# Closing a mixture-of-experts layer in slot order: gate and output row travel with the token, the final norm is made per pair of experts

**Profile.** One profiled execution on the slowest core, in us unless ns is written; L12 is line 12 of the kernel. 1 busy time (PEld: TensorE's weight loads), 2 busy tenths in 40 slices (PEclk: granted clock), 3 DMA queues, 4 the chain that ended last, 5 costly groups with the idle time before them and its releaser, 6 DMA issues.

```text
span 633.6 us, 10105 instructions
## 1 busy us (share of the span) xinstructions
PE 496.7 (78%) x3486; PEld 335.1 (53%) x3486; DVE 308.4 (49%) x647; ACT 262.7 (41%) x804; POOL 82.1 (13%) x112
## 2 busy tenths in 40 slices
PE   2999999999996684950799999993791784499780
PEld 1874875866853442740476666672330764255450
DVE  0135765664757579972122222222699964022114
ACT  3347646656654320220444333441395022175530
POOL 2210300301200000006000000003340001200003
PEclk9999999999999898865799999997797795699986
DMA  8989000000200300006899999921697007389933
GB/s 282 361 329 340 2 2 0 0 0 1 67 2 0 134 0 0 1 1 215 286 377 379 374 381 335 328 72 50 208 369 269 0 20 254 112 315 374 366 124 91
DMA packets 66740, 108.00 MB, mean 170 GB/s; under 512 B 4096, under 2 KB 52888, under 8 KB 66704
## 3 DMA queue, kind: packets, MB, share of 16 engines
q1 hardware_dynamic: 64064, 100.32, 45.3%
q0 software_dynamic: 2640, 7.21, 3.4%
HBM read 97.69 MB, written 9.83 MB: 170 GB/s over the span
## 4 chain that ended last, share of the span: by engine, by line
PE 63%; DVE 21%; issue 5%; DMA 4%; ACT 3%; POOL 2%; SPq 0%; POOLq 0%; DVEq 0%; ACTq 0%
PE bank L884 15%; PE bank L666 13%; PE bank L906 9%; PE bank L778 5%; PE bank L684 5%; PE bank L920 5%; PE bank L657 3%; PE bank L792 3%; DVE arena L1278 2%; DVE arena L1662 2%; DVE arena L1334 2%; DVE S L1663 2%; DMA arena<-in_x_dram 2%; PE bank L864 2%; POOL xs L601 1%
## 5 line engine op out<-in xcount | busy, mean ns | idle before, releaser
L884 PE MATMUL bank<-arena 128*32 128x256 f32 x1600 | 96.6, 396 | 6.7 <-issue 3.8
L666 PE MATMUL bank<-arena 128*128 128x256 f32 (+1 forms) x360 | 85.7, 386 | 0.0
L1579 DVE STREAM_TRANSPOSE arena<-bank 128x512 f32<-128x512 f32 x50 | 35.6, 715 | 91.2 <-PE bank L884 83.4
L884 PEld LDWEIGHTS bank<-arena 128*32 128x32 f32 x1600 | 51.3, 114 | 48.6 <-issue 16.3
L778 PE MATMUL bank<-arena 128*128 128x256 f32 (+1 forms) x212 | 73.5, 495 | 3.0 <-ACT arena L1117 2.2
L666 PEld LDWEIGHTS bank<-arena 128*128 128x128 f32 (+1 forms) x360 | 67.1, 194 | 8.0
L684 PE MATMUL bank<-arena 128*128 128x512 f32 x144 | 67.6, 593 | 0.0
L906 PE MATMUL bank<-arena 128*128 128x256 f32 x272 | 61.7, 380 | 0.6 <-DVE arena L1588 0.6
L778 PEld LDWEIGHTS bank<-arena 128*128 128x128 f32 x212 | 40.2, 199 | 28.6 <-issue 20.7
L906 PEld LDWEIGHTS bank<-arena 128*128 128x128 f32 x272 | 50.3, 190 | 7.5 <-ACT arena L1186 1.0
L1173 ACT ACTIVATE arena<-bank,cur 128x128 f32<-128x128 f32 x34 | 13.7, 453 | 88.3 <-PE bank L864 88.3
(11 more groups left out here) (228 smaller groups left out, 670.1 us busy)
## 6 DMA issues: line engine op xcount, KB each, us to landing
arena<-in_L_ffn_W_dram SPq DMA_DIRECT2D x34, 1024.0 KB, 9.0
arena<-in_L_ffn_W_dram SPq DMA_DIRECT2D x16, 2048.0 KB, 12.8
arena<-in_x_dram SPq DMA_DIRECT2D x6, 2016.0 KB, 14.4
arena<-xs SPq DMA_DIRECT2D x25, 128.0 KB, 8.6
ys<-arena POOLq DMA_DIRECT2D x25, 128.0 KB, 5.4
xs<-zeros SPq DMA_DIRECT2D x1, 2176.0 KB, 18.7
arena<-in_L_ffn_b_dram SPq DMA_DIRECT2D x17, 128.0 KB, 10.1
xs<-zeros SPq DMA_DIRECT2D x1, 1664.0 KB, 20.1
```

Of the source, the lines that this page charges most:

```text
L666: ins = pe.matmul(b_conv[p % 2][:, 0:C], patchT[0:kn, p % 2, k, :], convT[0:kn, k, :], start=(k == 0), stop=(k == NCH - 1))
L884: ins = pe.matmul(dst[q * QD:(q + 1) * QD, g % 2 * 256:g % 2 * 256 + 256].rearrange("p (f n) -> p f n", n=QD), xTs[:, s, k, own], columns( ...
L1579: ins = dve.transpose(h_pre[:, :, :].rearrange("p f (a g n) -> p a g f n", a=2, g=2)[:, half], b_h[s % 2][half][:, :].rearrange("p (g f n) ...
```

**Starting point.**

| | before |
|---|---|
| time, median of 3 (lowest to highest) | 638.46 us (637.74 to 638.94) |
| time of the profiled execution | 636.15 us |
| its span | 633.6 us |
| mean granted TensorE clock | 0.899 of full |
| busy: TensorE / VectorE / ScalarE / GpSimd | 496.7 / 308.4 / 262.7 / 82.1 us |
| last chain by engine: PE, DVE, DMA, POOL | 63%, 21%, 4%, 2% |
| scatter to `xs1` (GpSimd's five issues begin) | 536.7 us |
| first up product of this layer | 547.6 us |
| last down product ends | 616.7 us |
| end of span less that | 16.9 us |

**Task.**

```python
def _L1_ffn_ref(x, Wg, bg, W1, b1, W2, b2):
    xf = x.reshape(-1, d)                      # 640 tokens of 256
    cap = -(-n_tok // n_exp)                   # 40
    score = jax.nn.softmax(xf @ Wg + bg, axis=-1)
    gate = jnp.max(score, axis=-1)
    idx = jnp.argmax(score, axis=-1)
    onehot = jax.nn.one_hot(idx, n_exp, dtype=jnp.int32)
    pos = jnp.sum((jnp.cumsum(onehot, axis=0) - 1) * onehot, axis=-1)
    keep = pos < cap
    safe_pos = jnp.where(keep, pos, cap - 1)
    buf = jnp.zeros((n_exp, cap, d), x.dtype).at[idx, safe_pos].add(jnp.where(keep[:, None], xf, 0.0))
    h = jax.nn.relu(jnp.einsum('ecd,edh->ech', buf, W1) + b1[:, None, :])
    y = jnp.einsum('ech,ehd->ecd', h, W2) + b2[:, None, :]
    out = y[idx, safe_pos] * gate[:, None]
    out = jnp.where(keep[:, None], out, 0.0)
    return out.reshape(x.shape)
...
h = _layernorm(h + _L1_ffn_ref(h, ...), axis=-1)      # this is the output
```

**Change tried.** A row now has 258 columns: 256 of the token, the gate, and the number of its output row. They are scattered together, and all eight pairs' rows are loaded right after the scatter, ahead of the biases. Before the expert tiles every token is normed as it is without its expert, and GpSimd stores these blocks to the output. For each pair, VectorE multiplies the output by the gate, adds the token, takes statistics, and norms it one pair later; GpSimd scatters the normed rows to the output by their numbers. Empty slots have a row number out of bounds and are skipped. The store to `ys1`, the gather and the closing loop over blocks are gone. (Cut: counts of constants and semaphores, `zeros` two columns wider, the same edit of `turn_x` to read `xrow1`, `y_taken` for `y_ready` where the PSUM output is waited for.)

```diff
-    xs1 = nc.dram_tensor("xs1", [E1 * SLOT + T * P, C], F32, kind="Internal").ap()
-    ys1 = nc.dram_tensor("ys1", [E1 * SLOT, C], F32, kind="Internal").ap()
+    CX = C + 2
+    xs1 = nc.dram_tensor("xs1", [E1 * SLOT + T * P, CX], F32, kind="Internal").ap()
+    out_rows = out.rearrange("b t c -> (b t) c")
...
-        hB = at(o, T * C, "p (t c) -> p t c", t=T)
-        squares = at(o, 2 * INNER); o += T * C
+        hB_rows = at(o, T * CX, "p (t c) -> p t c", t=T)
+        hB = hB_rows[:, :, 0:C]
+        squares = at(o, 2 * INNER); o += T * CX
...
+        xrow1 = at(o, NPAIR * CX, "p (j c) -> p j c", j=NPAIR); o += 2 * T * C
+        kept = at(o, T * C, "p (t c) -> p t c", t=T); o += T * C
...
                 sp.wait_ge(ff.scattered, ff.scatters * 16)
+                if ff is ff1:
+                    for j in range(count):
+                        sp.dma_start(xrow1[:, j, :], xs[j * P:(j + 1) * P, :]).then_inc(ff.x_loaded[j], 16)
                 for j in range(ahead):
-                    load_x(ff, j, j, xs)
+                    if ff is ff0:
+                        load_x(ff, j, j, xs)
                     weights(j, j)[2](j)
...
-            for t in range(T):
-                sp.wait_ge(rows_ready, N_OUT - T + t + 1)
-                sp.dma_start(out[:, t, :], hA[:, t, :]).then_inc(out_stored, 16)
-            sp.wait_ge(out_stored, 16 * T)
+            for s in range(SLOTS1):
+                sp.wait_ge(ff1.y_stored[s], NPAIR // SLOTS1 * 16)
...
+            pool.iota(zeros[:, C + 1:CX].bitcast(I32), [[1, 1]], base=B * T, channel_multiplier=0).then_inc(consts_made, 1)
+            pool.iota(row_id[:, :], [[1, T]], base=0, channel_multiplier=T).then_inc(consts_made, 1)
...
             for t in range(T):
                 pool.indirect_dma_start(xs1, bass.IndirectOffsetOnAxis(ap=slotu[:, 0, t:t + 1], axis=0),
-                                        hB[:, t, :], None).then_inc(ff1.scattered, 16)
-            store_tiles(ff1, ys1, NPAIR)
-            for t in range(T):
-                pool.indirect_dma_start(yg[:, 0, t, :], None, ys1,
-                                        bass.IndirectOffsetOnAxis(ap=gslotu[:, t:t + 1], axis=0)).then_inc(gathered[t], 16)
+                                        hB_rows[:, t, :], None).then_inc(ff1.scattered, 16)
+
+            pool.wait_ge(rows_ready, N_OUT)
+            for t in range(T):
+                pool.dma_start(out[:, t, :], kept[:, t, :]).then_inc(out_stored, 16)
+            pool.wait_ge(out_stored, 16 * T)
+            store_tiles(ff1, NPAIR, lambda j, s: pool.indirect_dma_start(
+                out_rows, bass.IndirectOffsetOnAxis(ap=xrow1[:, j, C + 1:CX].bitcast(U32), axis=0), y_sb[:, s, :], None,
+                bounds_check=B * T - 1, oob_is_err=False))
...
                     if left > 2:
                         x_copied(ff, j + 2, (s + 2) % n, affine)
-                    activated(ff, j + 1, (s + 1) % n, func)
+                    if left > 1:
+                        activated(ff, j + 1, (s + 1) % n, func)
+                    if ff is ff1:
+                        std(s, s + 1, n_std + T + 2 + j)
...
+            std(SLOTS1, SLOTS1 + T, n_std + T + 1)
             expert_tiles(ff1, NPAIR, False, ACT.Relu)
-            for t in range(T):
-                std(t, t + 1, n_std + T + 1 + t)
...
-                dve.tensor_tensor(y_sb[:, s, :], b_y[:, 0:C], b2_r[:, s, :], ALU.add).then_inc(ff.y_ready, 1)
+                dve.tensor_tensor(y_sb[:, s, :], b_y[:, 0:C], b2_r[:, s, :], ALU.add).then_inc(ff.y_taken, 1)
+                dve.wait_ge(ff.y_taken, j + 1 + ff.slots)
+                if ff is ff0:
+                    dve.sem_inc(ff.y_ready, 1)
+                else:
+                    step(dve.scalar_tensor_tensor(y_sb[:, s, :], y_sb[:, s, :], xrow1[:, j, C:C + 1], xrow1[:, j, 0:C],
+                                                  ALU.mult, ALU.add))
+                    step(dve.bn_stats(stats[:, s, :], y_sb[:, s, :]))
+                    dve.bn_aggr(mv[:, s, :], stats[:, s, :]).then_inc(var_ready, 1)
+
+            def y_normed(ff, j, s):
+                n_std[0] += 1
+                rstd(s, s + 1, n_std[0])
+                normed(y_sb[:, s, :], y_sb[:, s, :], s).then_inc(ff.y_ready, 1)
...
                         turn_h(ff, j + 1, (s + 1) % n)
+                    if ff is ff1 and j:
+                        y_normed(ff, j - 1, (s - 1) % n)
                     y_read(ff, j, s, i, loads)
...
-            step(dve.reciprocal(gate[:, 2, :], gate[:, 1, :]))
+            dve.reciprocal(hB_rows[:, :, C], gate[:, 1, :])
+            dve.tensor_copy(hB_rows[:, :, C + 1].bitcast(I32), row_id[:, :])
...
-            step(dve.tensor_scalar(slotf[:, 0, :], slotf[:, 0, :], float(CAP), None, ALU.min))
-            step(dve.scalar_tensor_tensor(slotf[:, 0, :], bestf[:, :, 0], float(SLOT), slotf[:, 0, :], ALU.mult, ALU.add))
-            dve.tensor_copy(gslotu[:, :], slotf[:, 0, :])
-            step(dve.tensor_tensor(gate[:, 3, :], gate[:, 0, :], gate[:, 2, :], ALU.mult))
+            for t in range(T):
+                ins = dve.bn_stats(stats[:, SLOTS1 + t, :], hB[:, t, :])
+            step(ins)
+            for t in range(T):
+                ins = dve.bn_aggr(mv[:, SLOTS1 + t, :], stats[:, SLOTS1 + t, :])
+            ins.then_inc(var_ready, 1)
+            n_std[0] += 1
+            rstd(SLOTS1, SLOTS1 + T, n_std[0])
+            for t in range(T):
+                normed(kept[:, t, :], hB[:, t, :], SLOTS1 + t).then_inc(rows_ready, 1)
             expert_tiles(ff1, NPAIR, lambda j, s: None, 3)
-
-            def expert_row(t):
-                dve.wait_ge(gathered[t], 16 * 3)
-                return dve.scalar_tensor_tensor(hX[:, t, :], yg[:, 0, t, :], gate[:, 3, t:t + 1], hB[:, t, :],
-                                                ALU.mult, ALU.add)
-            normed_tiles(expert_row, None, hA)
+            y_normed(ff1, NPAIR - 1, (NPAIR - 1) % SLOTS1)
```

More of the change, by code:

```diff
@@ L112, in build_program @@
         IMG = CH * ROWS * IW
-        AR = 45400
+        AR = 46128
         arena = sb("arena", [P, AR])
@@ L216, in build_program @@
         b2_r = at(o, SLOTS1 * C, "p (s c) -> p s c", s=SLOTS1); o += SLOTS1 * C
-        yg = at(o, 2 * T * C, "p (k t c) -> p k t c", k=2, t=T); o += 2 * T * C
+        yg = at(o, 2 * T * C, "p (k t c) -> p k t c", k=2, t=T)
+        xrow1 = at(o, NPAIR * CX, "p (j c) -> p j c", j=NPAIR); o += 2 * T * C
+        assert NPAIR * CX <= 2 * T * C
+        kept = at(o, T * C, "p (t c) -> p t c", t=T); o += T * C
         assert o <= AR, o
@@ L242, in build_program @@
         hx = sb("hx", [P, 4, H8])
-        zeros = sb("zeros", [P, C])
+        zeros = sb("zeros", [P, CX])
+        row_id = sb("row_id", [P, T], I32)
         S0 = sb("S0", [P, T, H0, T])
@@ L271, in build_program @@
         slotu = sb("slotu", [P, 2, T], U32)
-        gslotu = sb("gslotu", [P, T], U32)
         cmp_t = sb("cmp_t", [1, NT0, E0])
@@ L343, in build_program, with __init__ @@
         class Ffn:
-            def __init__(self, name, slots, scatters):
+            def __init__(self, name, slots, scatters, x_slots):
                 self.slots = slots
@@ L353, in __init__ @@
                 self.scatters = scatters
-                self.x_loaded = [s(f"x_loaded{i}") for i in range(slots)]
+                self.x_loaded = [s(f"x_loaded{i}") for i in range(x_slots)]
                 self.w1_loaded = [s(f"w1_loaded{i}") for i in range(slots)]
@@ L363, in __init__ @@
                 self.down_ready = s("down_ready")
+                self.y_taken = s("y_taken")
                 self.y_ready = s("y_ready")
@@ L367, in __init__ @@
                 self.y_free = s("y_free")
-        ff0, ff1 = Ffn("ff0", SLOTS0, 2 * T), Ffn("ff1", SLOTS1, T)
+        ff0, ff1 = Ffn("ff0", SLOTS0, 2 * T, SLOTS0), Ffn("ff1", SLOTS1, T, NPAIR)
         block = ctx.enter_context(nc.Block())
@@ L385, in build_program @@
         N_VEC, N_TOKW, N_ROWS = 12, 6, 11
-        N_CONST = 11
+        N_CONST = 13
         R0 = 2 * NW + 1
@@ L441, in _ @@
             for dst in (xs0, xs1):
-                n = dst.shape[0] // P
-                sp.dma_start(dst.rearrange("(n p) c -> p n c", p=P), zeros[:, :].unsqueeze(1).to_broadcast([P, n, C]))\
+                n, width = dst.shape[0] // P, dst.shape[1]
+                sp.dma_start(dst.rearrange("(n p) c -> p n c", p=P), zeros[:, 0:width].unsqueeze(1).to_broadcast([P, n, width]))\
                     .then_inc(scratch_zeroed, 16)
@@ L470, in load_biases @@
             def load_biases(ff, j, s, biases):
-                sp.wait_ge(ff.y_ready, j + 1)
+                sp.wait_ge(ff.y_taken, j + 1)
                 for dst, src in biases:
@@ L499, in load_tiles @@
                     biases(j)
-                load_x(ff, n, 0, xs)
+                if ff is ff0:
+                    load_x(ff, n, 0, xs)
                 def body(j, s, i):
@@ L504, in body @@
                     up(j)
```

(27 more changed lines are left out.)

**Outcome.** Change in run time: -1.4%.

The kernel after took 628.57 us (median of 4, 626.99 to 632.11) where the kernel before took 638.1 (median of 4, the three runs told above and one more): the ratio is 0.986, with a 95% interval of 0.9831 to 0.9889. On 638.1 us that ratio is 8.9 us less (7.1 to 10.8); the two medians themselves lie 9.5 apart. The forecast was 12.6 us less; counted from the 638.46 us that it started from, the ratio gives 629.5, half a microsecond above its range. The profiled executions have spans of 633.6 and 625.2 us, 8.4 apart.

The account below looks back on a forecast made before the run. The second expert layer was taken as held by TensorE, then its weight loads, with only the tail after the last product: 638.46 - 11.4 (tail) - 1.5 (loads) + 0.3 (start) = 625.9 us, range 622.5 to 629.0.

Parts of the forecast that it names:

- The tail: From the last output add to the span's end: without store, gather and five norms it ends near 622.2, saving 11.4 us.
- the term of about 0.4 us for waits and closing: At the span's end, behind the last scatter's landing: waits and closing were taken to add about 0.4 us.
- The sum up to the last norm: After the last product: add 0.44 us, gated sum 0.45, then statistics, deviation and norm 1.52.
- a gap of 0.3 and one scatter: Behind the last norm: a gap of 0.3 us, then one scatter of 2.42 us from issue to landing.
- The gap before the scatter: Between the last norm and the last scatter's issue: taken as 0.3 us.
- The weight loads: DMA-full stretch before the last up product: 0.5 to 0.7 MB less saves 1.5 to 2 us; 1.5 counted.
- The start, with the extra columns, the eight row loads and the kept rows: Start of the second expert layer: extra columns and eight row loads may cost 0.3 us; kept-row work runs during the scatter.
- The feared loss: Pair norms on VectorE between transposes and add: 2 us for each of eight pairs, 16 us, giving 643 us; called unlikely.
- The milder form: Scatters on GpSimd slowed by VectorE's norms beside them: would cost 1 to 3 us; no separate chance given.

**Why the prediction had the direction right and the gain too large.**

The main cause of the gain: the tail after the last product lost its store, its gather back into token order and its loop of five norms. From the start of the last down product to the end of the span it took 20.63 us before and 14.18 after, 6.45 less, out of 8.4 between the two spans. The rest is the expert layer itself: 2.4 us less from the slot numbers to the last down product, while the slot numbers came 0.4 us later in the execution traced of the kernel after.

**The tail was sized at 11.4 us and gave 6.45.** This is the step that failed, and in it the term of about 0.4 us for waits and closing, which measured 5.0. The sum up to the last norm was nearly right: add, gated sum, statistics, deviation and norm took 2.6 us, with 2.4 forecast. The forecast then let the end follow "a gap of 0.3 and one scatter, which took 2.42 from issue to landing", and 0.4 for waits and closing, 3.1 in all. Measured from that norm to the end: 7.9 us, made of a gap of 0.8, 2.1 to the landing, and 5.0 in which no engine ran anything. The 5.0 us are what is called here the close of the program behind GpSimd: the time from its stream's last instruction or wait to the end of the span. In the kernel before, GpSimd's last issue ended at 625.7, 7.9 us ahead of the end, so its close was hidden under the norms and only SyncE's, about 0.4 us after its store had landed, was seen. The change made GpSimd the engine that finishes last, and so exposed it. Runs showed it: with one more wait on GpSimd for the output stores of SyncE, and nothing else, the kernel before took 643.62 us where it takes 637.81, a ratio of 1.0086 (1.0057 to 1.0114), and the stretch from the last norm to the end grew from 2.1 to 6.7 us. With its closing stores issued by GpSimd it took 641.28, and the span ended 5.3 us after GpSimd's last instruction. In the kernel after, making the last scatter a plain store left the time where it was (629.03 us), so that the scatter form is not the cause; taking only GpSimd's last wait out shortened the stretch from norm to end from 7.9 to 6.5 us (one execution), and giving the last store to SyncE shortened it to 3.6. The median of the latter kernel, 626.05 us, is not clear of the noise against the kernel after, so how much time that gives back is not shown by the medians. In the kernel after and the six experimental kernels the end lay 4.5 to 5.3 us after GpSimd was done, whether that was an issue, a landing of its own or a landing of SyncE's.

The Trainium skill, in "Runtime: NRT & Kernel Launch", section "The ~15µs preamble/postamble breakdown", lists stages that run behind a kernel: a barrier over all engines of about 1.5 us, a reset of semaphores of about 1.5, and a barrier with the rearming of DMA rings of about 2. Their sum, an estimate from that page, is near the 5.0 us seen behind GpSimd; behind SyncE the trace shows 0.4 us to the end of the span, so as a cost alike for every engine the trace does not bear it out. What GpSimd does in its 5 us no row shows, and it stays open.

**The gap before the scatter** was taken as 0.3 us and measured 0.78. With a plain store in the same place it was 0.29, so the indirect form with its bound had 0.5 us more before its issue. This is part of the same failed sum.

**The weight loads were sized at 1.5 us, and gave 1.7.** The forecast took 0.5 to 0.7 MB out of the stretch in which DMA is the limit, as the row loads of four pairs moved ahead of it and empty slots are skipped; by rate times length it was about 0.8 MB, an estimate from the rows. No run took the two sources apart. From the issue of the fifth pair's weights to the last up product it took 49.6 to 50.2 us in three traces with the old layer code, and 48.1 to 48.9 in four with the new; 1.7 is the difference of the means.

**The start, with the extra columns, the eight row loads and the kept rows, was sized at 0.3 us and cost 1.8.** In the means of the same traces the first up product ended 16.8 us after VectorE began to write the slot numbers with the old code, and 18.6 with the new. 1.2 of it is a later start: the row loads were issued 8.0 us after the slot numbers with the old code and 8.45 to 8.94 with the new, and took longer to give the first rows. With the stores of the kept rows left out, one trace had 3.38 us from the issue of these loads to the product, where the four with them had 3.62 to 4.52, but the loads were not issued earlier (8.90). Wider rows may be the rest; this was not run, and the cause stays open. The other 0.5 is in the product's duration, which differed by 1.6 us between traces of the same code.

**What was not counted: the clock of the last up product.** Behind an idle time of 3.8 to 4.1 us it took 5.35 to 6.33 us, at a mean granted clock of 0.68 to 0.57 of full speed, so for the greater part at the lower level; behind 1.7 to 1.9 us it took 3.73 us, at 1.00. The shorter wait for weights thus paid twice in three of the four executions; in the fourth the wait was 2.55 us, and the product took 5.38 at 0.68. The gain in the mean is 1.9 us. Start, loads and clock together: the last down product began 1.9 us sooner in the mean, where 1.2 was forecast. So the error of this part is small by luck: a start that cost 1.5 us more than forecast and a clock gain of 1.9 us that was not in the sum nearly cancel.

**The feared loss did not come.** That the per-pair norm, 2 us on VectorE, would delay the pairs was priced at 16 us and called unlikely. In the trace it did not happen: before the add and before the first transpose of a middle pair VectorE still waited about 2.75 us for the down product and 0.33 for the up product, where it had waited 3.24 and 1.53. The milder form, scatters slowed by VectorE's norms beside them, was priced at 1 to 3 us; the last scatter was issued 0.13 us later than before, and the row loads behind the scatters 0.4 to 0.9 us later, with wider rows as another possible reason.

All together: 11.4 - 6.45 is 5 us too much in the tail, and the layer gave 0.7 more than forecast in the mean. That turns the forecast gain of 12.6 us into about 8.3, against 8.4 between the two traced spans and 8.9 by the ratio of all executions.

**What to carry to other kernels.**

Before moving the last store of a program to another engine, look at how long each engine has been done when the span ends: an engine's close is free only while it is hidden, and behind GpSimd it was 5 us here. Let GpSimd's stream end early, without a closing wait that another engine also does, and leave the last transfer to SyncE where its form allows; in the trace this took 4.2 us off the stretch behind the last norm. Where loads bound a stretch, a microsecond less of waiting can be worth more than itself, as TensorE keeps its clock.

**What the runs showed of the hardware.**

The close of the program behind GpSimd took 5.0 us (4.5 to 5.3 in seven traces), against 0.4 us behind a landed store of SyncE. It followed a bare wait just as it followed a DMA.

GpSimd's record of an indirect DMA is 0.98 us long and ends before the data are there: the landing came 2.1 us after its start with DMA free, and up to 7.0 us after it while weights were loading, 5.6 in the median of the eight output scatters. The Trainium skill says the same in "Perfetto Trace Analysis", section "DMA Instruction — SWDGE (GPSIMD)": the profiler's end is where the descriptors have been generated. By that, the trace agrees.

TensorE's granted clock was 0.50 over the last 4 us of the kernel after, long behind its last product; that is the lower of its two levels (1.2 and 2.4 GHz). It was 1.00 through the pairs. In the eight traces the last up product had a mean of 0.57 to 0.68 behind idle times of 2.55 to 4.08 us, and of 1.00 behind 1.66 to 1.88 us.
